# Three elementwise steps of a recurrence moved from VectorE to GpSimd, with the written order of all steps fitted anew

## The chip, the core and the metric

The program runs on one core of a Trainium2 chip. The core has five engines with a queue of instructions each: PE (TensorE, matmuls), DVE (VectorE), ACT (ScalarE), POOL (GpSimd) and SP (SyncE, which issues the DMAs here). An engine takes its own instructions in order; between engines there are only semaphores. The metric is the device time of one execution in microseconds (us).

## What is computed

The program is a whole network in one launch: a Fourier operator on 32 images, an attention block, a block of sliced attention, a recurrence, and a mixture of experts. The change is in the recurrence alone (`L1_attn` of the reference), which works on 32 sequences of T = 192 tokens with D = 64 channels:

```python
def step(S, inp):
    r_t, dec_t, k_t, v_t, kk_t, a_t = inp
    b_t = kk_t * a_t
    sa = jnp.einsum('bvk,bk->bv', S, -kk_t)
    S = S * dec_t[:, None, :] + sa[:, :, None] * b_t[:, None, :] + v_t[:, :, None] * k_t[:, None, :]
    o_t = jnp.einsum('bvk,bk->bv', S, r_t)
    return (S, o_t)
...
g = jax.nn.sigmoid(xg @ A_g) @ B_g
mu = jnp.mean(o, axis=-1, keepdims=True)
var = jnp.var(o, axis=-1, keepdims=True)
o = (o - mu) * jax.lax.rsqrt(var + EPS) * gn_w + gn_b
o = o + jnp.sum(r * k * r_k, axis=-1, keepdims=True) * v
return o * g @ W_o
```

Since the last line multiplies by the gate g, the kernel computes `(o - mu) * rsqrt(var + eps) * (g * gn_w) + (bonus * v + gn_b) * g`. So there are five elementwise steps behind the recurrence proper: scale the gate (g * gn_w), form the bonus (bonus * v + gn_b), gate the bonus (times g), multiply the normalised output by the scaled gate, add the gated bonus.

## The kernel before

**Tiling.** Two sequences share the 128 partitions and make a pair, n = 0 to 15. The 192 tokens of a pair are 3 chunks of 64. Almost every tile of a pair is 128 partitions by 192 elements of f32. Inside a chunk the token-to-token recurrence is solved with 64x64 matrices: a triangular matrix is inverted in five levels (`level_a`, `level_u`, `level_b`, `level_x`, `level_xt`), and then three chunks are run one after the other with the state S handed on (`right_side`, `copy_right`, `solve`, `copy_u`, `advance`, `keep_state`).

**Order.** Two pairs, an even one (tiles numbered 0) and an odd one (tiles numbered 1), are in flight at a time and make a turn; there are 8 turns. Each engine has a list of steps, each with a phase, and `staggered` (L711) writes the engine's instructions in the order of `100 * turn + 15.7 * (pair is odd) + phase`. The phases are no times that anything waits for: they set only which instruction stands before which in an engine's queue. Every step begins with the semaphore waits that it needs. A step that waits holds up all that is written behind it on that engine.

**The steps that the prediction speaks of**, with their lines in the profile:

- `normalise` L1822 (xn), `turn_x` L1830, `delta` L1845 (dl), `mix` L1853 (xm, four instructions), `project_a` L1861, `copy_proj` L1871 to L1875 (kk, K, R, nr), `project_b` L1884 and L1888: the input side of a pair.
- `keys_root` L1949 (a reciprocal) to `keys_decay` L1970 (bka), `matrices` L1977, the masks L2013 to L2031, the levels L2043 to L2071: the middle.
- `take_gate` L2089 and L2090 copies the gate g and the bonus factor out of PSUM. `scale_gate` L2098 makes gw, `add_bonus` L2104 makes bo, `gate_bonus` L2109 multiplies bo by g.
- `right_side` L2120, `copy_right` L2135 (rh), `solve` L2140, `copy_u` L2155 (us), `advance` L2163, `keep_state` L2173 and L2175 (S): the chunks.
- `norm_stats` L2185, `norm_mean` L2191, `norm_eps` L2196 on DVE, `norm_root` L2200 on POOL (rs), `norm_apply` L2205, `norm_gate` L2212, `norm_bonus` L2217 on DVE (all three write o), `turn_out` L2222 on PE, `copy_ot` L2227 on ACT, `project_out` L2232 on PE, `add_out` L2237 on DVE (into H): the output side.
- `first` and `norm` are two layer norms (`turn_norm`) of the result, in instructions of two pairs each: `centre` L1658 to L1662, `variance` L1672 and L1674 on DVE, a square on ACT, `root` L1679 on POOL, and for the first of them `scale` L1684 on DVE. They prepare the block that follows.

Counting is by semaphore: `gpre` counts the gate steps of a pair parity (three in a turn), `fin` counts apply, gate and bonus. The barrier behind the recurrence waits for every engine, POOL's roots included.

Of the kernel before, what the change touches and what calls it, by code (L numbers as in the profile page):

```python
# [11 lines left out]
ALU = mybir.AluOpType  # L12
# [663 lines left out]
D = 64  # L676
# [1013 lines left out]
def recurrence(nc, ctx, work, m, d, nth):  # L1690
# [3 lines left out]
    s = Names()  # L1694
# [544 lines left out]
    def with_index(f, j):  # L2239
# [8 lines left out]
                tensor=r([(-37.8, turn_x), (-15.4, project_a), (-8.6, project_b), (-4.4, second), (2.9, cumulate), (15.6, matrices),  # L2248
                          (18.5, tokmaj), (20.3, with_index(level_a, 0)), (22.5, with_index(level_b, 0)),
                          (25.4, with_index(level_a, 1)), (28.3, with_index(level_b, 1)), (30.8, with_index(level_a, 2)),  # L2250
                          (32, with_index(level_b, 2)), (34.7, with_index(level_a, 3)), (36.5, bonus),
                          (39.5, with_index(level_b, 3)), (42.7, with_index(level_a, 4)), (45.5, with_index(level_b, 4)),
                          (46.7, with_index(right_side, 0)), (48.3, with_index(solve, 0)), (51.7, with_index(advance, 0)),
                          (53.4, with_index(right_side, 1)), (56.9, with_index(solve, 1)), (59.7, with_index(advance, 1)),
                          (61.5, with_index(right_side, 2)), (63.1, with_index(solve, 2)), (64.3, with_index(advance, 2)),
                          (79.1, turn_out), (84, project_out)]),
# [221 lines left out]
```

## Time and profile before

| | us |
|---|---|
| median of 3 runs | 2323.57 (2317.78 to 2326.29) |
| the profiled execution | 2312.45 |
| its span | 2310.7 |
| the recurrence in it | 1612 to 2047 |
| PE busy over the span | 1883.0 (81%) |
| DVE busy | 1491.8 (65%) |
| ACT busy | 1058.7 (46%) |
| POOL busy | 162.4 (7%) |
| mean granted TensorE clock | 0.894 |

Busy time is the time in which at least one instruction of an engine runs. Instructions of DVE overlap a little: one is shown as 0.35 us long, but the next begins 0.27 us after it. The idle time that a row shows in brackets is the time for which the engine had nothing to run just before that row, with the engine and line whose instruction ended it. The granted clock is a share of TensorE's full speed of 2.4 GHz; it takes the values 1.0 and 0.5 (1.2 GHz), and what lies between is a mean over a stretch.

### The profile page before, as it was taken

To read this page: it belongs to the slowest core of one execution; us is meant where nothing else is said; L and a number is where in the kernel's file an instruction comes from. 1 tells how busy PE (TensorE), PEld (TensorE's weight loads), DVE (VectorE), ACT (ScalarE), POOL (GpSimd) and SP (SyncE) were. 2 spreads that over 40 slices of the span, in tenths; PEclk is the share of its full clock that TensorE was granted. 3 is DMA by queue.
4 is the path that set the end of the run, shared out by engine and by line. 5 is a ranking of instruction groups with operands and counts; after the bars stand their busy time and mean duration, and the time that the engine had idled before them with its cause. 6 is when DMAs were issued, how large, how long until landed. Compare 5 with 4: busy or idle time off the path is not lost. (4 is left out here: it accounts for less than half of the span.)

```text
span 2310.7 us, 67561 instructions
## 1 busy us (share of the span) xinstructions
PE 1883.0 (81%) x30239; PEld 1437.9 (62%) x30239; DVE 1491.8 (65%) x3290; ACT 1058.7 (46%) x1833; POOL 162.4 (7%) x106
## 2 busy tenths in 40 slices
PE   5699877898778987779938867886888888858996
PEld 3465665666656666666426656665776777746775
DVE  7656666566656666666544556775778888854543
ACT  5745766456655566555413324443334333312332
POOL 4000000000000000000010022221000000020000
PEclk8889989899888998889968979998989899957998
DMA  2100000100001000000030000000000000000001
GB/s 84 48 2 3 3 2 2 43 1 4 3 2 43 2 4 2 2 2 1 8 82 1 1 1 3 4 3 3 2 2 2 2 3 3 3 1 1 1 1 28
DMA packets 20632, 23.43 MB, mean 10 GB/s; under 512 B 16774, under 2 KB 18823, under 8 KB 19654
## 3 DMA queue, kind: packets, MB, share of 16 engines
q1 hardware_dynamic: 20344, 19.12, 3.0%
q8 instruction: 239, 3.92, 0.7%
q14 instruction: 49, 0.39, 0.1%
HBM read 17.01 MB, written 2.10 MB: 8 GB/s over the span
## 5 line engine op out<-in xcount | busy, mean ns | idle before, releaser
L573 ACT ACTIVATE fno_V<-ps,fno_wb_col 128x512 f32<-128x512 f32 x256 | 164.2, 687 | 211.8 <-DVE fno_XS L521 211.8
L521 DVE BATCH_NORM_STATS2 fno_XS<-ps 128x6 f32<-128x512 f32 x256 | 165.8, 689 | 132.9 <-PE ps L474 132.9
L322 DVE COPY fno_stage<-ps 128x512 f32<-128x512 f32 x200 | 137.7, 691 | 132.8 <-PE ps L229 128.1
L290 ACT ACTIVATE fno_XS<-ps 32x288 f32<-32x288 f32 x256 | 171.5, 670 | 44.5 <-PE ps L257 36.0
L287 DVE COPY fno_XS<-ps 32x288 f32<-32x288 f32 x256 | 171.7, 671 | 27.9 <-PE ps L257 17.9
L474 PEld LDWEIGHTS ps<-fno_iy,fno_XS 48*128 48x128 f32 x2048 | 124.5, 187 | 104.7 <-issue 104.7
L296 ACT ACTIVATE fno_V<-fno_V,fno_agg 128x512 f32<-128x512 f32 x192 | 148.3, 808 | 4.0 <-DVE fno_agg L557 2.6
L474 PE MATMUL ps<-fno_iy,fno_XS 48*128 48x128 f32 x2048 | 149.0, 285 | 0.0
L471 PE MATMUL ps<-fno_V,fno_conv 64*64 64x512 f32 x1024 | 140.4, 619 | 0.6
L229 PE MATMUL ps<-fno_ident,fno_V 128*128 128x128 f32 x768 | 135.4, 305 | 0.0
L250 PE MATMUL ps<-fno_ident,fno_stage 128*128 128x128 f32 x300 | 66.3, 362 | 79.7 <-DVE fno_XS L287 66.2
L240 PE MATMUL ps<-fno_fy,fno_stage 128*32 128x48 f32 x6400 | 117.6, 219 | 13.4 <-DVE fno_stage L322 7.2
L1583 PEld LDWEIGHTS ps<-weights,moe_ht 128*128 128x128 f32 x768 | 105.4, 193 | 31.8 <-issue 0.9
L240 PEld LDWEIGHTS ps<-fno_fy,fno_stage 128*32 128x32 f32 x6400 | 90.4, 117 | 53.2 <-issue 40.4
L1576 ACT ACTIVATE moe_ht<-ps 128x384 f32<-128x384 f32 x128 | 62.7, 490 | 131.1 <-PE ps L1571 131.1
L1571 PE MATMUL ps<-moe_XTA,weights 128*128 128x384 f32 x256 | 112.5, 522 | 7.2 <-DVE H L1566 7.2
L302 ACT ACTIVATE fno_stage<-ps 128x384 f32<-128x384 f32 x100 | 47.6, 479 | 134.8 <-PE ps L250 112.8
L409 DVE COPY fno_stage<-ps 32x192 f32<-32x192 f32 x192 | 91.1, 475 | 26.4 <-PE ps L400 20.5
L229 PEld LDWEIGHTS ps<-fno_ident,fno_V 128*128 128x128 f32 x768 | 96.7, 156 | 11.7 <-ACT fno_V L296 1.6
L250 PEld LDWEIGHTS ps<-fno_ident,fno_stage 128*128 128x128 f32 x300 | 44.9, 185 | 94.6 <-issue 89.6
L290 ACT ACTIVATE fno_stage<-ps 32x192 f32<-32x192 f32 (+1 forms) x193 | 93.7, 485 | 21.3 <-PE ps L400 16.7
L1583 PE MATMUL ps<-weights,moe_ht 128*128 128x64 f32 x768 | 101.3, 269 | 0.0
(377 smaller groups left out, 4004.5 us busy)
## 6 DMA issues: line engine op xcount, KB each, us to landing
fno_W<-in_modes SPq DMA_DIRECT2D x4, 2304.0 KB, 8.9
out<-H SPq DMA_DIRECT2D x6, 256.0 KB, 4.7
H<-in_txt SPq DMA_DIRECT2D x4, 256.0 KB, 5.2
fno_V<-in_grid SPq DMA_DIRECT2D x2, 336.0 KB
fno_XS<-in_x SPq DMA_DIRECT2D x1, 512.0 KB
fno_V<-in_lifts SPq DMA_DIRECT2D x1, 512.0 KB
image_tokens<-fno_XS SPq DMA_DIRECT2D x16, 32.0 KB
H<-image_tokens SPq DMA_DIRECT2D x2, 256.0 KB, 3.8
```

Source lines behind the costliest of these rows:

```text
L229: mm = pe.transpose(ps[:, t % 3, P * j:P * (j + 1)], source[:, q, piece], ident[:])
L240: mm = pe.matmul(ps[h, 3 + t // 2 % 2, c:c + 48], VB[t % 3][:, j, h], fy[:], start=True, stop=True)
L287: return op(dst, src)
L290: return nc.scalar.activation(dst, src, ACT.Copy)
L296: act.activation(v, v, ACT.Relu, bias=shift, scale=scale).then_inc(s_v, 1)
L322: nc.vector.tensor_copy(VB[t % 3].rearrange("p t n -> p (t n)"), ps[:, t % 3, :]).then_inc(s_vb, 1)
L471: pe.matmul(bank[e][HALVES[r ^ e], :], conv[h, h], V[h, 2 * p + e, 512 * s:512 * (s + 1)], start=True, stop=False, skip_group_check=True)
L474: mm = [pe.matmul(bank[e][:, P * j:P * (j + 1)], G2[64 * e:64 * e + HK, s, j, :], iy[64 * e:64 * e + HK, :], start=False, stop=True, skip_ ...
L521: nc.vector.bn_stats(stats[:, unit(p, s, e), :], ps[:, 4 + 2 * (s % 2) + e, :]).then_inc(s_st, 1)
L573: act.activation(V[:, 2 * p + e, 512 * s:512 * (s + 1)], ps[:, 4 + 2 * (s % 2) + e, :], ACT.Identity, bias=wb_col[:]).then_inc(s_vw, 1)
L1571: pe.matmul(hb(e)[:, 0:NC * P], w1[:, HID * e:HID * (e + 1)], pair(XTA, n, NC * P), start=True, stop=True).then_inc(s.hid, 1)
L1583: mm = pe.matmul(ps[:, 3 * k + c, D * e:D * (e + 1)], ht[e % 2][:, P * c:P * (c + 1)], w2[:, D * e:D * (e + 1)], start=True, stop=True)
```

## The change

`scale_gate`, `gate_bonus` and `norm_bonus` are issued on POOL instead of DVE. `norm_gate`, which stays on DVE, now waits for the third count of `gpre` and no longer for the first, since the two POOL steps and the DVE step `add_bonus` all count on it. In all four lists of steps nearly every phase is another number; the lag between the pairs (15.7) is the same. No semaphore, tile or buffer is added.

```diff
-    def scale_gate(dve, n, k):
-        dve.wait_ge(s.gate, n + 1)
-        nc.vector.tensor_tensor(gw[k][:], g[k][:], over(rowsb[:, 2 * D:3 * D]), ALU.mult).then_inc(gpre[k], 1)
+    def scale_gate(pool, n, k):
+        pool.wait_ge(s.gate, n + 1)
+        nc.gpsimd.tensor_tensor(gw[k][:], g[k][:], over(rowsb[:, 2 * D:3 * D]), ALU.mult).then_inc(gpre[k], 1)
...
-    def gate_bonus(dve, n, k):
-        dve.wait_ge(gpre[k], at_gate(n, 1))
-        nc.vector.tensor_tensor(bo[k][:], bo[k][:], g[k][:], ALU.mult).then_inc(gpre[k], 1)
+    def gate_bonus(pool, n, k):
+        pool.wait_ge(gpre[k], at_gate(n, 1))
+        nc.gpsimd.tensor_tensor(bo[k][:], bo[k][:], g[k][:], ALU.mult).then_inc(gpre[k], 1)
...
     def norm_gate(dve, n, k):
         dve.wait_ge(fin[k], at_norm(n, 0))
-        dve.wait_ge(gpre[k], at_gate(n, 0))
+        dve.wait_ge(gpre[k], at_gate(n, 2))
         nc.vector.tensor_tensor(o[k][:, :, 0:D], o[k][:, :, 0:D], gw[k][:], ALU.mult).then_inc(fin[k], 1)
 
-    def norm_bonus(dve, n, k):
-        dve.wait_ge(fin[k], at_norm(n, 1))
-        dve.wait_ge(gpre[k], at_gate(n, 2))
-        nc.vector.tensor_tensor(o[k][:, :, 0:D], o[k][:, :, 0:D], bo[k][:], ALU.add).then_inc(fin[k], 1)
+    def norm_bonus(pool, n, k):
+        pool.wait_ge(fin[k], at_norm(n, 1))
+        pool.wait_ge(gpre[k], at_gate(n, 2))
+        nc.gpsimd.tensor_tensor(o[k][:, :, 0:D], o[k][:, :, 0:D], bo[k][:], ALU.add).then_inc(fin[k], 1)
...
-                gpsimd=r([(71.1, norm_root), (138.6, first.root), (259.9, norm.root)]))
+                gpsimd=r([(38.7, scale_gate), (57.5, gate_bonus), (66.7, norm_root), (72, norm_bonus), (177.2, first.root),
+                          (453.3, norm.root)]))
```

What the tables do to the queues is seen at three places.

DVE, start of a turn, before: the even pair's output side (o0) beside the odd pair's last chunks (rh1, us1, S1) and the next even pair's input (dl0, xm0).

```order
L2205 TENSOR_SCALAR rw_o0<-ps,rw_mv0,rw_rs0 128x64 x3
L1684 TENSOR_TENSOR SQ<-XC,rstd 128x384
L2175 SCALAR_TENSOR_TENSOR rw_S1<-rw_S1,rw_ce1,ps 128x64
L2212 TENSOR_TENSOR rw_o0<-rw_o0,rw_gw0 128x3x64
L2135 TENSOR_SCALAR rw_rh1<-ps 128x64
L2217 TENSOR_TENSOR rw_o0<-rw_o0,rw_bo0 128x3x64
L2109 TENSOR_TENSOR rw_bo1<-rw_bo1,rw_g1 128x192
L1845 TENSOR_TENSOR rw_dl0<-rw_xf0 128x192
L2155 COPY rw_us1<-ps 128x64
```

After, the same place:

```order
L2205 TENSOR_SCALAR rw_o0<-ps,rw_mv0,rw_rs0 128x64 x3
L2175 SCALAR_TENSOR_TENSOR rw_S1<-rw_S1,rw_ce1,ps 128x64
L2212 TENSOR_TENSOR rw_o0<-rw_o0,rw_gw0 128x3x64
L2135 TENSOR_SCALAR rw_rh1<-ps 128x64
L1845 TENSOR_TENSOR rw_dl0<-rw_xf0 128x192
L1672 TENSOR_REDUCE ssq<-SQ 128x6
L1674 TENSOR_SCALAR var<-ssq 128x6
L2155 COPY rw_us1<-ps 128x64
L1853 SCALAR_TENSOR_TENSOR rw_xm0<-rw_dl0,weights,rw_xf0 128x192 x2
```

The layer norm's scale (L1684) no longer stands before S1, adding and gating the bonus are gone, and a variance (L1672, L1674) has come between dl0 and us1.

DVE, somewhat later in the turn, before: the odd pair's output side (o1) and the copies of the next even pair's projection (kk0 to nr0).

```order
L2205 TENSOR_SCALAR rw_o1<-ps,rw_mv1,rw_rs1 128x64 x3
L1871 TENSOR_SCALAR rw_kk0<-ps,weights 128x192
L1872 COPY rw_K0<-ps 128x192
L1873 COPY rw_R0<-ps 128x192
L1875 TENSOR_TENSOR rw_nr0<-rw_kk0 128x192
L2212 TENSOR_TENSOR rw_o1<-rw_o1,rw_gw1 128x3x64
L2217 TENSOR_TENSOR rw_o1<-rw_o1,rw_bo1 128x3x64
L1845 TENSOR_TENSOR rw_dl1<-rw_xf1 128x192
```

After:

```order
L2205 TENSOR_SCALAR rw_o1<-ps,rw_mv1,rw_rs1 128x64 x3
L2212 TENSOR_TENSOR rw_o1<-rw_o1,rw_gw1 128x3x64
L1871 TENSOR_SCALAR rw_kk0<-ps,weights 128x192
L1872 COPY rw_K0<-ps 128x192
L1873 COPY rw_R0<-ps 128x192
L1875 TENSOR_TENSOR rw_nr0<-rw_kk0 128x192
L1845 TENSOR_TENSOR rw_dl1<-rw_xf1 128x192
L1853 SCALAR_TENSOR_TENSOR rw_xm1<-rw_dl1,weights,rw_xf1 128x192 x2
```

The odd pair's gate now stands before the four copies instead of behind them, and its bonus is gone from the queue.

POOL, between turns, before: only roots.

```order
L1679 TENSOR_TENSOR rstd<-var,mhalf 128x6
L2200 TENSOR_TENSOR rw_rs0<-rw_ve0,rw_mh 128x3
L2200 TENSOR_TENSOR rw_rs1<-rw_ve1,rw_mh 128x3
L1679 TENSOR_TENSOR rstd<-var,mhalf 128x6
L2200 TENSOR_TENSOR rw_rs0<-rw_ve0,rw_mh 128x3
L1679 TENSOR_TENSOR rstd<-var,mhalf 128x6
```

After, one turn from the two scaled gates on:

```order
L2098 TENSOR_TENSOR rw_gw0<-rw_g0,weights 128x192
L2098 TENSOR_TENSOR rw_gw1<-rw_g1,weights 128x192
L2109 TENSOR_TENSOR rw_bo0<-rw_bo0,rw_g0 128x192
L2200 TENSOR_TENSOR rw_rs0<-rw_ve0,rw_mh 128x3
L2217 TENSOR_TENSOR rw_o0<-rw_o0,rw_bo0 128x3x64
L2109 TENSOR_TENSOR rw_bo1<-rw_bo1,rw_g1 128x192
L2200 TENSOR_TENSOR rw_rs1<-rw_ve1,rw_mh 128x3
L2217 TENSOR_TENSOR rw_o1<-rw_o1,rw_bo1 128x3x64
L1679 TENSOR_TENSOR rstd<-var,mhalf 128x6
```

All three moved steps of both pairs stand here, each root of the output side directly ahead of the addition of its pair; the odd pair's gated bonus is behind the even pair's addition. From the fifth turn on one more L1679 stands between rs0 and o0. At the end of the recurrence the last six instructions are L1679; before, the last three were.

## Rows read from the trace of the kernel before

**Rows 1.** Windows: us, busy us (instructions) of each engine, clock, DMA; the whole recurrence
```profile
1612.00:2047.00 435.00, 361.05 (x6736) 309.01 (x6736) 354.72 (x1222) 150.34 (x336) 35.14 (x33) 0.90 0.01 2
```

**Rows 2.** Windows, one turn each, from one even pair's root to the next; last, seven summed
```profile
1819.06:1871.47 52.41, 45.79 (x842) 39.25 (x842) 44.15 (x152) 18.73 (x42) 4.31 (x5) 0.90 0.01 2
...
1871.47:1921.74 50.27, 41.94 (x842) 35.60 (x842) 43.67 (x152) 18.80 (x42) 4.30 (x4) 1.00 0.01 2
...
sum 363.72, PE 312.36 PEld 267.41 DVE 305.09 ACT 130.56 POOL 27.57; mean PE 44.62 PEld 38.20 DVE 43.58 ACT 18.65 POOL 3.94
```

**Rows 3.** Waits of PE over those seven turns: us, times, longest
```profile
PE ps L1977 <- DVE rw_bka L1970: 10.2, 7, 1.5
...
PE ps L2120 <- DVE rw_S L2175: 6.3, 7, 1.0
...
PE ps L2222 <- DVE rw_o L2217: 3.8, 5, 1.1
```

**Rows 4.** Groups of instructions by line, DVE: busy us, mean ns, idle before
```profile
L2217 DVE TENSOR_TENSOR rw_o<-rw_o,rw_bo 128x192 f32<-128x192 f32 x16 | 5.7, 353 | 0.3
```

**Rows 5.** Timeline, start of the turn at 1819: start us, us, what, idle before
```profile
1820.70 0.55 DVE L1684 TENSOR_TENSOR SQ<-XC,rstd 128x384 f32<-128x384 f32 x1
...
1821.17 0.28 DVE L2175 SCALAR_TENSOR_TENSOR rw_S<-rw_S,rw_ce,ps 128x64 f32<-128x64 f32 x1
...
1821.50 0.33 PE L2120 MATMUL ps<-rw_S,rw_ar 64*64 64x64 f32 x4 [0.96 <-DVE rw_S L2175]
...
1822.02 0.35 DVE L2217 TENSOR_TENSOR rw_o<-rw_o,rw_bo 128x192 f32<-128x192 f32 x1
...
1822.29 0.35 DVE L2109 TENSOR_TENSOR rw_bo<-rw_bo,rw_g 128x192 f32<-128x192 f32 x1
```

**Rows 6.** Windows of 2 us there; the clock is the third number from the end
```profile
1820.00:1822.00 2.00, 1.04 (x28) 0.91 (x28) 1.83 (x7) 0.00 (x0) 1.19 (x1) 1.00 0.00 0
...
1822.00:1824.00 2.00, 2.00 (x27) 1.44 (x21) 2.00 (x9) 0.41 (x2) 0.00 (x0) 0.55 0.00 0
```

**Rows 7.** Timeline of the same turn, odd pair's first projection and its copy
```profile
1833.75 1.57 PE L1861 MATMUL ps<-rw_xm,weights 128*128 128x192 f32 x8
...
1835.59 0.41 DVE L1871 TENSOR_SCALAR rw_kk<-ps,weights 128x192 f32<-128x192 f32 x1
```

**Rows 8.** Timeline of the turn at 1871, odd pair's gate, bonus and turning
```profile
1880.56 0.35 DVE L2212 TENSOR_TENSOR rw_o<-rw_o,rw_gw 128x192 f32<-128x192 f32 x1
...
1880.94 0.36 DVE L2217 TENSOR_TENSOR rw_o<-rw_o,rw_bo 128x192 f32<-128x192 f32 x1
...
1881.36 0.54 PE L2222 MATMUL ps<-tok_ident,rw_o 128*65 128x128 f32 x3 [1.11 <-DVE rw_o L2217]
```

**Rows 9.** Groups of instructions by line, POOL, slices and recurrence
```profile
L1198 POOL TENSOR_TENSOR sl_w<-sl_w,sl_rec 128x1024 f32<-128x1024 f32 x24 | 45.9, 1914 | 150.1 <-DVE sl_rec L1192 150.1
...
L1679 POOL TENSOR_TENSOR rstd<-var,mhalf 128x6 f32<-128x6 f32 x24 | 32.0, 1334 | 219.2 <-DVE var L1674 219.2
...
L1060 POOL TENSOR_TENSOR H<-H,weights 128x3072 f32<-128x3072 f32 x1 | 5.6, 5622 | 9.8 <-PE ps L1167 9.8
```

**Rows 10.** Line L1144 (two SBUF inputs), ns min/median/max; then timeline, POOL and DVE at once
```profile
L1144 DVE TENSOR_TENSOR sl_xn<-XC,rstd x8: 541/546/1103, 1367.6 to 1552.7; 128x378 f32<-128x378 f32 x8
...
1386.26 4.07 POOL L1198 TENSOR_TENSOR sl_w<-sl_w,sl_rec 128x1024 f32<-128x1024 f32 x2 [2.64 <-DVE sl_rec L1192]
...
1387.46 1.10 DVE L1144 TENSOR_TENSOR sl_xn<-XC,rstd 128x378 f32<-128x378 f32 x1
```

**Rows 11.** Timeline of the tail, from the last pair's output to the last root
```profile
2037.91 0.35 DVE L2237 TENSOR_TENSOR H<-H,ps 128x192 f32<-128x192 f32 x1 [1.85 <-PE ps L2232]
...
2040.24 0.55 DVE L1672 TENSOR_REDUCE ssq<-SQ 128x6 f32<-128x384 f32 x1 [0.59 <-ACT SQ L1667]
...
2045.55 0.17 DVE L1674 TENSOR_SCALAR var<-ssq 128x6 f32<-128x6 f32 x1
...
2045.80 1.32 POOL L1679 TENSOR_TENSOR rstd<-var,mhalf 128x6 f32<-128x6 f32 x1 [2.11 <-DVE var L1674]
```

More of the change, by code:

```diff
@@ L2247, in recurrence @@
     return dict(sync=sync, zero=zero,
[L2248 to L2256, printed above, removed]
@@ L2274, in recurrence @@
-                gpsimd=r([(71.1, norm_root), (138.6, first.root), (259.9, norm.root)]))
+                tensor=r([(-40.5, turn_x), (-19.6, project_a), (-12.6, project_b), (-7.6, second), (-1.3, cumulate),
+                          (10.3, matrices), (12.1, tokmaj), (16.1, with_index(level_a, 0)), (19.9, with_index(level_b, 0)),
+                          (21.3, with_index(level_a, 1)), (22.3, with_index(level_b, 1)), (25.5, with_index(level_a, 2)),
+                          (27.7, with_index(level_b, 2)), (30.6, with_index(level_a, 3)), (30.8, bonus),
+                          (34.2, with_index(level_b, 3)), (36.1, with_index(level_a, 4)), (37, with_index(level_b, 4)),
+                          (39.8, with_index(right_side, 0)), (41.6, with_index(solve, 0)), (43.4, with_index(advance, 0)),
+                          (47.2, with_index(right_side, 1)), (51.5, with_index(solve, 1)), (52.4, with_index(advance, 1)),
+                          (53.7, with_index(right_side, 2)), (55.5, with_index(solve, 2)), (58.6, with_index(advance, 2)),
+                          (73.5, turn_out), (79, project_out)]),
@@ new lines, in recurrence @@
+                scalar=r([(-31.4, copy_xf), (-14.6, copy_za), (-11.3, copy_v), (-3.8, sigmoids), (-1.5, finish_decay), (-0.5, root),
+                          (1.7, decays), (16.4, copy_tokmaj), (20.8, with_index(level_x, 0)), (23.8, with_index(level_x, 1)),
+                          (28.9, with_index(level_x, 2)), (35.9, with_index(level_x, 3)), (73.8, copy_ot),
+                          (110.2, first.square_step), (294.1, norm.square_step)]),
+                vector=r([(-104.4, normalise), (-28.9, delta), (-26, with_index(mix, 0)), (-22.9, with_index(mix, 1)),
+                          (-13.8, copy_proj), (-5, rates), (-1.2, keys_norm), (3.8, keys_root), (3.81, keys_scale), (7.2, keys_k),
+                          (8.2, keys_b), (8.5, keys_decay), (10.2, keys_last), (15.4, mask_first), (15.6, mask_eye),
+                          (17.1, mask_levels), (18, with_index(level_u, 0)), (20.3, with_index(level_xt, 0)),
+                          (21.9, with_index(level_u, 1)), (25, with_index(level_xt, 1)), (26.3, with_index(level_u, 2)),
+                          (27.1, mask_k), (31.5, with_index(level_xt, 2)), (32.8, with_index(level_u, 3)),
+                          (34.8, with_index(level_xt, 3)), (35.3, take_gate), (36.4, with_index(level_u, 4)),
+                          (37.8, with_index(level_xt, 4)), (40.3, with_index(copy_right, 0)), (43.2, with_index(copy_u, 0)),
+                          (46.4, with_index(keep_state, 0)), (50, with_index(copy_right, 1)), (50.2, add_bonus),
+                          (51.7, with_index(copy_u, 1)), (52.8, with_index(keep_state, 1)), (54.5, with_index(copy_right, 2)),
+                          (57, with_index(copy_u, 2)), (61.4, norm_stats), (63.1, norm_mean), (64.5, norm_eps), (67.7, norm_apply),
+                          (68.8, norm_gate), (83.3, add_out), (97.3, first.centre), (156.7, first.variance), (181.1, first.scale),
+                          (276.2, norm.centre), (296.8, norm.variance)], prep),
```

17 lines of the change are left out of this document (removed).

## Prediction

> **What bounds the kernel now.** I read the stage first. The recurrence holds 435 of 2310.7 us; in it PE is busy 361 us (83%), DVE 355 (82%), POOL 35 [rows 1]. No engine is full and two are nearly so; the change can only touch this stage. Then one turn at a time: seven turns take 363.72 us together, 51.96 each. One of them, with the clock at 1.00 throughout, takes 50.27, the one before it, at a mean clock of 0.90, takes 52.41 [rows 2]. So a turn is two things: a pattern of waits that repeats, and a clock that sometimes falls.
>
> The pattern is in PE's waits [rows 3]. It waits for the keys (L1977 for bka) in each of the seven turns, 10.2 us together; for the state (L2120 for S1) in each, 6.3 us; at `turn_out` (L2222 for o) 3.8 us, most of it in three turns with 1.1 us each, the turns that start at full clock. In between DVE waits for PE. The end of a turn is therefore set in turns by PE and by DVE, and an instruction taken from DVE is worth its time only where PE waits for DVE next.
>
> **What the change removes.** Three instructions of each of 16 pairs, 48; the row of the bonus, 353 ns, stands for the three lines [rows 4]. In DVE's queue one of them costs less than that: in the row of the turn at 1819 the bonus starts at 1822.02 and the next at 1822.29 [rows 5], so 0.27 us. 48 x 0.27 = 13.0 us, 1.6 per turn, is the most that the removal alone can give.
>
> **Where it lies on the path.** Four places.
>
> (a) Start of a turn. S1 stands behind the layer norm's scale L1684, which holds DVE from 1820.70 to 1821.17, and PE sits idle 0.96 us for S1 [rows 5]. In the new order L1684 is behind, so S1 is 0.47 earlier. Between rh1 and us1 the old order has bonus, gated bonus and dl (3 x 0.27 = 0.81); the new one has dl and a variance, which by the tail's rows is 0.55 and 0.17 [rows 11], so with their overlap about 0.97 together. At low clock PE takes longer than that to reach `advance` and the 0.47 stands; at full clock PE is there at once, us1 becomes what is late, 0.16 of the 0.47 goes back, and the rest goes to the mixing (xm0), now cut in two by the statistics. I take 0.47 for the turns with a low start, 0 for those with a full one.
>
> (b) The odd output. The odd pair's gate and bonus stood behind four copies. In the turn at 1871 the gate starts at 1880.56, the bonus at 1880.94, PE waits 1.11 us for them [rows 8]. Now the gate is ahead of the copies and the bonus runs on POOL beside them: the 1.1 us wait goes. What is late next is the odd mixing xm1: gate, bonus and an xn leave its path (3 x 0.27), a centre of the layer norm (L1658 to L1662, about 1.27 by the durations of its like in rows 11, twice 0.55 and 0.17) has been put into its middle, so it ends 0.46 later while PE comes 1.1 earlier. I take back 0.45. Net 0.65, in three turns.
>
> (c) The odd pair's copy kk1 starts at 1835.59, but its projection's last matmul ended at 1833.75 + 1.57 = 1835.32 [rows 7]: DVE was 0.27 late. With two instructions fewer ahead of it DVE is on time: 0.27 in every turn.
>
> (d) The keys. The layer norm's centre and an xn stood between kk0 and the keys and are put behind them, so the wait at L1977 (1.5 us, each turn) nearly vanishes. I count nothing for it: DVE has the same work before the first level's U0 whatever the order, even a variance of 0.65 more, so PE waits later what it does not wait here. The scaled gates and the even gated bonus were among levels and chunks where PE is full; nothing either.
>
> Low-start turns: 0.47 + 0.27 = 0.74, four times, 3.0. Full-start turns: 0.65 + 0.27 = 0.92, three times, 2.8. The eighth, last turn has (a) alone: 0.5. Together 6.3 us.
>
> **What the change adds.** POOL's price for 128x192 is not in the trace. From 128x1024 at 1914 ns and 128x3072 at 5622 ns [rows 9] it is 1.81 ns per element and about 0.06 fixed: 0.41 us. The bounds are 0.35, DVE's own, and 1.33, what a power of six columns takes there [rows 9]. I take 0.41, by the row of the same kind of operation. POOL's load is 48 x 0.41 = 20 us on top of 35 of 435, so it is no bound. From the fifth turn on a second root, 1.33 us, stands ahead of the even addition. Without cover it would cost 4 x 1.33 = 5 us; but DVE's three applies, S1 and the gate run meanwhile, which the addition must wait for anyway, so I take 0. At `turn_out` of the even pair PE has a right side and a solve to do after S1, over 1 us, which hides 0.41 plus two hand-overs.
>
> In the tail nothing hides. From the last H at 2037.91 to the last root's end at 2045.80 + 1.32 [rows 11] the path is layer norm only. The new order puts a variance before the last centre and another before the very last one, each 0.55 and a small one, 0.65 together: +1.3. The last addition on POOL instead of DVE: +0.2. Of the six roots now at the end, the ones that are early run while DVE works. So +1.5.
>
> **The shared read path.** While POOL ran two of its 128x1024 multiplications, DVE's L1144, both inputs in SBUF, took 1.10 us against a median of 0.546, and the two POOL instructions took 4.07 against 2 x 1.91 [rows 9, 10]: each held the other up. Most DVE instructions near the moved steps read PSUM, but dl0 and xm0 behind the even gate have two SBUF inputs. I take this as a wait of 0 to 0.4 us per turn at dl0, and inside the terms above. The Trainium skill says it as a rule (SBUF — State Buffer, "Who interferes with whom"): a DVE instruction with two SBUF inputs and a GpSimd instruction that reads SBUF exclude each other for the whole instruction. By that rule the waits are whole POOL instructions, and the rival below is what it would come to; the row above agrees with it.
>
> **Sum.** -6.3 + 1.5 = -4.8. The profiled execution would go from 2312.45 to 2307.7. It lay 11.1 under the median of the runs shown, so I predict 2323.57 - 4.8 = 2318.8, say 2319 us.
>
> **Rivals.**
> The clock. At the start of the turn at 1819 PE is busy 1.04 of 2 us while it waits for S1, and the clock is at 0.55 in the next 2 us [rows 6]; the turn at 1871 begins with the same waits and keeps 1.00. So these turns are on the edge, and 0.5 to 1 us less idle may keep the clock up. Were all seven turns like the one of 50.27 us, that would give 363.72 - 351.9 = 11.8 us more: 2319 - 12 = 2307, and with a keys' wait that really goes, to 2302. Against it: (d) gathers idle time in one place, and the turns differ without any change.
> The gain is hidden. If PE paces every turn (its 83% speak for it, its waits of 20 us in rows 3 against), only the tail's 1.5 is left: 2325.
> The lock, the slower side. If each of the 48 POOL instructions stops DVE as in rows 10, by 1.10 - 0.546 = 0.55 us, that costs 26.6 us against 13.0 removed: +13.6, with the tail +15, 2339. It decides from 24 of the 48 on. For it: back-to-back DVE work at the even gate, where POOL's two instructions follow each other. Against: at the scaled gates DVE mostly has a PSUM input.
> That the moved steps don't leave DVE is excluded by the order.
>
> **Chances.** Forecast (2319) 0.38, clock (2307 and below) 0.32, hidden (2325) 0.16, lock (2339) 0.14. A measurement of this kernel tells about 0.5%, 11.6 us, from no change. Faster by more: the clock case and the forecast's edge, 0.36. Slower by more: 0.14. Within: 0.50. The forecast's own range is 2312 to 2326; with the others 2302 to 2334.
>
> **What would show it.** In the new profile: L2098, L2109 and L2217 on POOL, 16 each, near 0.41 us; DVE busy in the stage down by 12 to 13 us; the wait L2120 for S1 down from 0.96 to about 0.5; no 1.1 us wait at L2222; the wait at L1977 gone and longer ones at L2043 and L2060; the tail 1.5 us longer; a low-clock turn near 51.7 and a full one near 49.4. L1845 or L1853 clearly over their 0.35 us would be the lock. The prediction is wrong if turns at full clock are not shorter than 50, if the mean clock of the turns moves by more than 0.03, or if removing the keys' wait shortens a turn by itself.

## The result, and the profile after

| | before | after |
|---|---|---|
| median of 6 runs, us | 2323.1 (2317.3 to 2326.3) | 2344.0 (2337.0 to 2348.5) |
| the profiled execution, us | 2312.45 | 2345.9 |
| the recurrence in it, us | 435 | 460.8 |
| seven turns, us | 363.7 | 385.7 |
| from the first turn's even root to the last root, us | 369.5 | 390.8 |

The changed kernel is slower: ratio 1.009, 95% interval 1.0069 to 1.0111. The forecast was 2319 us with a range to 2334, so both the size and the sign were wrong. The profiled execution of after came late to the recurrence already (1619 instead of 1612 us), in code that is the same in both; that is not the change. From the first root to the last it takes 21.2 us more, and the medians differ by 20.9.

The first view of after is its stage and turns. Columns: us; busy us and instructions of PE, PEld, DVE, ACT and POOL; granted clock; DMA.

```profile
1619.20:2080.00 460.80, 365.99 (x6736) 312.58 (x6736) 350.04 (x1174) 149.73 (x336) 63.75 (x81) 0.89 0.01 2
...
1836.79:1891.62 54.83, 44.31 (x842) 37.70 (x842) 43.38 (x146) 18.68 (x43) 6.54 (x10) 0.94 0.01 2
...
sum 385.66, PE 318.31 PEld 271.82 DVE 299.19 ACT 129.61 POOL 48.30; mean PE 45.47 PEld 38.83 DVE 42.74 ACT 18.52 POOL 6.90
```

Against [rows 1, 2]: a turn takes 55.10 us on average where it took 51.96. DVE has 48 instructions fewer and PE exactly as many as before, and yet six of the seven turns are longer than the same turn of before (the second is not: 52.6 against 53.3). No turn of after is at full clock throughout; of before one was.

Cut each turn in two, and it shows where. The cut is DVE's L2027, which masks the even pair's levels. "Ends" is from the even root to there: output side, input side, keys. "Middle" is from there to the next even root: levels and chunks. Means of seven turns: ends 25.68 before and 25.38 after, middle 26.28 before and 29.72 after. By these means, which mix turns at either clock, all of the loss is in the middle. The two halves of a turn that has full clock in both, before:

```profile
1871.47:1896.04 24.57, 19.91 (x260) 16.21 (x262) 22.84 (x78) 12.52 (x27) 2.98 (x3) 1.00 0.01 2
...
1896.04:1921.74 25.70, 22.03 (x590) 19.39 (x586) 20.83 (x75) 6.28 (x15) 1.32 (x1) 1.00 0.01 3
```

and of after a middle with its usual spell at the low clock, and the ends of the next turn, which have full clock:

```profile
1862.16:1891.62 29.46, 23.83 (x588) 21.42 (x584) 19.69 (x68) 4.51 (x13) 1.74 (x4) 0.88 0.01 3
...
1891.62:1916.94 25.32, 20.48 (x260) 16.27 (x262) 23.59 (x80) 14.16 (x31) 6.09 (x7) 1.00 0.01 1
```

At full clock even the ends are not shorter but 0.75 us longer (25.32 against 24.57). That their mean is 0.3 shorter is the clock: before, four of seven turns began at the low level, after only two.

Why the ends are not shorter stands in DVE's queue ahead of the masks, here in after (columns: start, duration, what):

```profile
1855.78 0.35 DVE L1970 TENSOR_TENSOR rw_bka<-rw_k,rw_ci 128x192 f32<-128x192 f32 x1
...
1858.04 0.54 DVE L1672 TENSOR_REDUCE ssq<-SQ 128x6 f32<-128x384 f32 x1
...
1858.68 0.55 DVE L1658 TENSOR_REDUCE msum<-H 128x6 f32<-128x384 f32 x1
...
1860.23 0.35 DVE L2013 TENSOR_TENSOR rw_X<-ps,weights 128x192 f32<-128x192 f32 x1
```

The last key (bka) starts 18.99 us after the root at 1836.79; before, in the turn at full clock, it is 20.50. But the first mask (L2013) follows 4.45 us later, before only 2.16, because an xn, a variance and a centre of the layer norms now stand between the two. In the old order both variances of a turn stood in the middle; in the new one they stand in the ends. The second turn of after, in which the second layer norm has not begun (one centre and one variance fewer), has ends of 23.90 us at full clock:

```profile
1728.56:1752.46 23.90, 20.34 (x260) 16.27 (x262) 21.93 (x75) 13.12 (x29) 4.81 (x6) 1.00 0.01 2
```

PE's waits over the seven turns of after: us, times, longest.

```profile
PE ps L2060 <- DVE rw_U L2048: 12.9, 21, 1.0
PE ps L2043 <- DVE rw_XT L2020: 12.8, 7, 2.1
PE ps L2043 <- ACT rw_X L2067: 10.8, 27, 0.4
PE ps L2140 <- DVE rw_rh L2135: 10.2, 28, 0.5
...
PE ps L2161 <- DVE rw_us L2155: 4.2, 6, 0.7
PE ps L2120 <- DVE rw_S L2175: 3.4, 7, 0.5
```

Against [rows 3], the wait for the keys at L1977 is gone and one of 12.8 us at the first level (L2043 for XT) has come, a little longer than the 10.2 that it replaces. The wait for S is down from 6.3 to 3.4 and the one at `turn_out` is gone: at these two places the ends did what was forecast. The largest wait, for U at L2060, was 13.7 us before and is no news. But `level_a` waits for X 27 times, `solve` for rh 28 times and `advance` for us 6 times. In the trace of before the first two were 14 times (6.0 us) and 7 times (2.3 us). All waits of PE in the middle come to 3.1 us a turn before and 5.3 after.

What that is can be seen on PE late in the middle. Columns: start, duration, what, then the idle time ahead of it and who ended it.

```profile
1878.73 0.33 PE L2060 MATMUL ps<-rw_U,rw_XT 64*64 64x64 f32 x4 [0.46 <-DVE rw_U L2048]
...
1881.70 0.33 PE L2161 MATMUL ps<-rw_us,rw_bkt 64*64 64x64 f32 x4 [0.70 <-DVE rw_us L2155]
...
1888.73 0.33 PE L2140 MATMUL ps<-rw_rh,rw_XT 64*64 64x64 f32 x4 [0.47 <-DVE rw_rh L2135]
```

Each of these is the second of two PE steps with only a copy of DVE between them: `level_a` then `level_b`, `solve` then `advance`, `right_side` then `solve`. Before, a step of the other pair stood between the two and PE worked through the copy. In the refitted table three such pairs of steps have come to stand next to each other: `level_a 4` at 36.1 and `level_b 4` at 37 ahead of the odd pair's `level_a 1`, `solve 0` at 41.6 and `advance 0` at 43.4 (the odd pair's `level_b 2` has the same 43.4, and the lower pair goes first), `right_side 2` at 53.7 and `solve 2` at 55.5.

The second thing is the clock. The start of the middle on PE:

```profile
1858.84 0.93 PE L1930 MATMUL ps<-weights,rw_wt 64*128 64x128 f32 x6
1861.83 0.56 PE L2043 MATMUL ps<-rw_X,rw_lv 64*64 64x64 f32 x12 [2.06 <-DVE rw_XT L2020]
1863.42 0.33 PE L2060 MATMUL ps<-rw_U,rw_XT 64*64 64x64 f32 x4 [1.03 <-DVE rw_U L2048]
...
1866.13 0.48 PE L2060 MATMUL ps<-rw_U,rw_XT 64*64 64x64 f32 x4 [0.46 <-DVE rw_U L2048]
```

and windows of the same stretch, PE's busy time first and the granted clock third from the end:

```profile
1860.00:1862.00 2.00, 0.17 (x5) 0.17 (x7) 1.97 (x8) 1.97 (x4) 0.00 (x0) 1.00 0.00 0
1862.00:1864.00 2.00, 0.97 (x31) 0.84 (x31) 2.00 (x4) 0.85 (x3) 0.00 (x0) 1.00 0.00 0
1864.00:1866.00 2.00, 1.24 (x24) 0.91 (x20) 1.54 (x5) 0.33 (x1) 0.00 (x0) 0.56 0.00 0
1866.00:1868.00 2.00, 1.55 (x24) 1.36 (x24) 1.90 (x8) 0.28 (x2) 0.00 (x0) 0.50 0.00 0
```

PE is busy 0.17 and 0.97 of 2 us, and then the clock falls from 2.4 to 1.2 GHz; the same four matmuls that took 0.33 us take 0.48. Added up over windows of 1 us, the clock is at the low level for 2.9 us of the middle of a turn before, and for 8.0 us after; in the ends 4.4 and 2.2.

### The profile page after: what moved, and what is told of

Read it like the earlier page. It is cut to its first block and busy times, and to the rows that moved or that the text cites. A ratio compares the mean times of both kernels' runs of the same rounds, so it can differ in the third digit from the quotient of the medians.

```text
span 2344.1 us, 67561 instructions
## 1 busy us (share of the span) xinstructions
PE 1898.0 (81%) x30239; PEld 1449.1 (62%) x30239; DVE 1487.8 (63%) x3242; ACT 1058.2 (45%) x1833; POOL 190.5 (8%) x154
## 5 line engine op out<-in xcount | busy, mean ns | idle before, releaser
L240 PE MATMUL ps<-fno_fy,fno_stage 128*32 128x48 f32 x6400 | 117.8, 219 | 13.4 <-DVE fno_stage L322 7.2
L240 PEld LDWEIGHTS ps<-fno_fy,fno_stage 128*32 128x32 f32 x6400 | 90.5, 117 | 53.3 <-issue 40.5
L409 DVE COPY fno_stage<-ps 32x192 f32<-32x192 f32 x192 | 91.2, 475 | 26.9 <-PE ps L400 21.0
```

Source lines behind the costliest of these rows:

```text
L240: mm = pe.matmul(ps[h, 3 + t // 2 % 2, c:c + 48], VB[t % 3][:, j, h], fy[:], start=True, stop=True)
```

## The experiments

Two theories stood against each other at first: O, the new order of levels and chunks costs the time; L, the moved steps cost it, by GpSimd's durations and the shared read path. Later ones: P, steps that hang together stand next to each other on PE; C, no single place but order or clock as a whole; K, PE's clock, which falls after sparse stretches. Every kernel was timed beside the kernel before on the same chip; "ratio" is against that. The table has them all; per turn are means of seven turns in the one profiled execution.

| kernel | median us | ratio, 95% interval | ends | middle | low clock, us a turn |
|---|---|---|---|---|---|
| before | 2321 to 2324 | 1 | 25.7 | 26.3 | 7.3 |
| after | 2344.0 | 1.0090 [1.0069, 1.0111] | 25.4 | 29.7 | 10.2 |
| move only | 2324.5 | 0.9999 [0.9977, 1.0021] | 26.0 | 26.8 | 8.8 |
| order only | 2356.8 | 1.0124 [1.0095, 1.0152] | 26.4 | 30.2 | 13.7 |
| new ends, old middle | 2362.1 | 1.0168 [1.0121, 1.0216] | 29.3 | 28.2 | 18.0 |
| old ends, new middle | 2374.0 | 1.0197 [1.0165, 1.0228] | 28.4 | 30.4 | 13.6 |
| one pair parted | 2337.8 | 1.0084 [1.0053, 1.0115] | 25.0 | 29.4 | 11.2 |
| three pairs parted | 2334.3 | 1.0057 [1.0029, 1.0086] | 25.6 | 28.4 | 13.1 |
| and turn_x moved | 2333.7 | 1.0036 [1.0009, 1.0064] | 26.0 | 28.0 | 13.1 |
| pairs joined in the old order | 2334.9 | 1.0055 [1.0023, 1.0086] | 27.2 | 27.4 | 7.8 |
| turn_x early, old order | 2320.6 | 0.9980 [0.9950, 1.0010] | 25.4 | 26.3 | 5.3 |
| fills in the old order, moved | 2316.2 | 0.9967 [0.9940, 0.9993] | 24.9 | 26.1 | 2.0 |
| fill in the changed kernel | 2332.3 | 1.0039 [1.0020, 1.0059] | 25.3 | 28.2 | 4.9 |
| fill and pairs parted | 2314.7 | 0.9968 [0.9941, 0.9994] | 25.2 | 26.0 | 4.4 |
| the same, steps on VectorE | 2315.6 | 0.9978 [0.9950, 1.0005] | 25.8 | 25.6 | 3.4 |
| before, with fills | 2312.3 | 0.9946 [0.9921, 0.9971] | 24.5 | 26.4 | 2.9 |
| two fills and pairs parted | 2310.5 | 0.9957 [0.9933, 0.9982] | 24.9 | 25.4 | 1.5 |

### The two parts of the change apart

Move only: the steps on GpSimd, the phases of before.

```diff
-                gpsimd=r([(71.1, norm_root), (138.6, first.root), (259.9, norm.root)]))
+                gpsimd=r([(43.4, scale_gate), (63, gate_bonus), (71.1, norm_root), (78.5, norm_bonus), (138.6, first.root),
+                          (259.9, norm.root)]))
```

> The three steps on GpSimd, every step at the place in the order that it had before (norm_gate waits for the third gate step, as in the changed kernel). Theory O, the new order of the levels and chunks is what costs: 2312 to 2324, against 2323 of before and 2344 of the changed kernel, and a turn near 51.5 us. Theory L, the steps on GpSimd cost (0.57 to 0.64 us each, and a held-up DVE instruction beside them): 2338 to 2346, a turn near 55.

Order only: the changed kernel's tables, with the three steps on VectorE at the phases that they have there on GpSimd.

```diff
-                gpsimd=r([(38.7, scale_gate), (57.5, gate_bonus), (66.7, norm_root), (72, norm_bonus), (177.2, first.root),
+                gpsimd=r([(66.7, norm_root), (177.2, first.root),
```

> The new order, with the three steps back on DVE at the places in it that they have on GpSimd. Theory O: 2344 to 2356, as slow as the changed kernel or slower by up to the 13 us of DVE time. Theory L: 2316 to 2326, as before.

Moving alone makes no difference that the times can show, and the order alone costs 29 us by the ratio, 33 by the medians. Theory L falls as the cause of the loss. Once the new order is there, moving may even take 8 to 13 us back (1.0124 to 1.0090), but the intervals of the two still meet. The gain of 4.8 us that was forecast does not show in move only either. Why is in PE's waits of that kernel:

```profile
PE ps L2222 <- POOL rw_o L2217: 6.4, 6, 1.6
```

In [rows 3] the longest wait at L2222 was 1.1 us; now it is 1.6. In the old order PE waits for exactly the moved addition: at full clock the ends take 25.04 us instead of 24.57.

### Halves exchanged

New ends, old middle: the changed kernel, with the phases of levels, chunks, bonus, mask_k, take_gate, add_bonus and turn_x as before, less 4.3, on all engines (as an example the chunks' start on PE).

```diff
-(39.8, with_index(right_side, 0)), (41.6, with_index(solve, 0)), (43.4, with_index(advance, 0)),
+(42.4, with_index(right_side, 0)), (44, with_index(solve, 0)), (47.4, with_index(advance, 0)),
```

> The changed kernel, with the levels, chunks, turn_x, take_gate, add_bonus, bonus and mask_k at their old phases less 4.3, so that they stand among each other as before; the rest of the new order. Theory O: the stretch from the even pair's first level to the next turn's start goes from 28.6 back to about 25 us, time 2312 to 2326 (the state of the odd pair has come behind two other instructions at the seam, which may cost 0.5 us a turn). Theory L: 2340 to 2346.

Old ends, new middle: the reverse, on the basis of move only, phases of after plus 4.3.

```diff
-(46.7, with_index(right_side, 0)), (48.3, with_index(solve, 0)), (51.7, with_index(advance, 0)),
+(44.1, with_index(right_side, 0)), (45.9, with_index(solve, 0)), (47.7, with_index(advance, 0)),
```

> The three steps on GpSimd, the old order outside, and the levels, chunks, turn_x, take_gate, add_bonus, bonus and mask_k at their new phases plus 4.3. Theory O: 2338 to 2352, the loss is in that stretch. Theory L: like e1.

Both missed what was expected by theory O, the first by over 30 us and the second by over 20. The reason in the first is the seam. The two halves of one table overlap in time with halves of the neighbouring turn, and a shift by a constant puts the odd pair's last copies behind other steps. PE's waits of the first, over seven turns:

```profile
PE ps L2161 <- DVE rw_us L2155: 15.6, 14, 2.0
```

That wait had been 4.2 us in after. The middle did come down (29.7 to 28.2), the ends went up by 3.9. The second shows the new middle at 30.4 us on old ends too, but it has a seam as well. So these two speak for O and settle nothing; single phases had to be moved.

### Single pairs of steps

One pair parted: the changed kernel, one number.

```diff
-(43.4, with_index(advance, 0))
+(43.5, with_index(advance, 0))
```

> The changed kernel with one number moved (advance of chunk 0 on TensorE from 43.4 to 43.5), so that the odd tile's level_b 2 stands between solve 0 and advance 0, as it did before. Theory P (pairs that hang together stand next to each other on TensorE): the wait for rw_us of 0.6 us a turn at L2161 goes, with up to 1.1 us of what follows it, in 8 turns: 2335 to 2340 us. Theory C (the turns are longer by the clock or by the order as a whole, not by single pairs): 2344 within its interval, and the wait turns up elsewhere.

Three pairs parted:

```diff
-(37, with_index(level_b, 4)) ... (43.4, with_index(advance, 0)) ... (55.5, with_index(solve, 2))
+(37.5, with_index(level_b, 4)) ... (43.5, with_index(advance, 0)) ... (55.6, with_index(solve, 2))
```

> The changed kernel with three numbers moved on TensorE, so that a step of the other tile stands between level_a 4 and level_b 4, between solve 0 and advance 0, and between right_side 2 and solve 2. Theory P: nearly all of the 3.4 us a turn between the first U0 and the next root comes back, 2318 to 2326 us, and the TensorE waits for rw_X, rw_rh and rw_us fall from 3.0 us a turn there to about 1. Theory C: 2340 to 2348 us, the stretch stays at 29 to 30 us.

And turn_x moved, in addition:

```diff
-(-40.5, turn_x)
+(-45.5, turn_x)
```

> As the kernel with three pairs parted, and turn_x of the next tile moved from behind the odd tile's advance 0 to behind right_side 2 (-40.5 to -45.5), which parts right_side 2 and solve 2 of the odd tile too. Theory P: another 0.3 to 0.5 us a turn, 2314 to 2323 us. Theory C: as the three pairs, within 2 us.

Pairs joined in the old order, on the basis of move only (`level_b 1` is moved by a hair to stay behind `level_b 4`):

```diff
-(-37.8, turn_x) ... (28.3, with_index(level_b, 1)) ... (45.5, with_index(level_b, 4)) ... (51.7, with_index(advance, 0)) ... (63.1, with_index(solve, 2))
+(-32, turn_x) ... (28.32, with_index(level_b, 1)) ... (44.01, with_index(level_b, 4)) ... (48.7, with_index(advance, 0)) ... (61.6, with_index(solve, 2))
```

> The reverse: three steps on GpSimd in the order of before (2324.5 us), and only TensorE's level_b 4, advance 0, solve 2 and turn_x moved so that the pairs stand next to each other as in the changed kernel; the other engines keep the order of before. Theory P: 2 to 3.4 us a turn more between the first U0 and the next root, 2340 to 2352 us. Theory C: 2322 to 2328 us.

One pair alone cannot be told from the changed kernel. With all pairs parted and `turn_x` moved the ratio goes from 1.0090 to 1.0036, and the intervals no longer meet. Joined in the old order they cost 10 to 13 us, from 0.9999 to 1.0055, though part of it stands in the ends. So P holds, in both directions, but in the times it has only about half of the price that was expected of it. At full clock the price is plainer: the middle with joined pairs takes 26.9 to 27.1 us in six of the seven turns, where that of move only takes 25.4. In the ends the low level lasts 6.8 us a turn instead of 4.4, which is the part that stands there. PE's waits of the kernel with turn_x moved:

```profile
PE ps L2043 <- DVE rw_XT L2020: 12.8, 7, 2.1
PE ps L2060 <- DVE rw_U L2048: 10.3, 14, 1.0
...
PE ps L2140 <- DVE rw_rh L2135: 2.3, 7, 0.3
```

In the middle PE now waits 2.9 us a turn, less than before (3.1), and yet the middle takes 28.0 us against 26.3. PE is busy there for longer with the same matmuls. What is left is no wait: it is the clock, low for 13.1 us a turn.

### The clock

Idle PE time was filled with matmuls of the identity by itself whose results nobody reads, into columns that are free then. The function, and where the changed kernel calls it:

```diff
+    def fill(pe, k, pairs):
+        for h in (half(0), half(1)) * pairs:
+            pe.matmul(bank(k, 1)[h, 448:512], eye[h], eye[h], start=True, stop=True, skip_group_check=True)
+
     def level_a(pe, n, k, j):
         if j == 0:
+            if k == 0:
+                fill(pe, 1, 14)
             pe.wait_ge(masked[k], at_mask(n, 1))
```

> The changed kernel (2344 us) with 14 pairs of matmuls (1.6 us) that nobody reads ahead of the even tile's level_a 0, where TensorE waits 2.06 us for rw_XT. Theory K: the low spell behind the first U0 (8.0 us a turn) gets shorter or goes; as the matmuls there run at half clock for it, 1 to 3 us a turn come back: 2322 to 2337 us. Theory P alone: 2344 to 2348 us.

The same in the kernel with the pairs parted and turn_x moved:

> The changed kernel with its pairs parted and turn_x moved (2333.7 us), and the same 14 pairs of matmuls ahead of the even tile's level_a 0. Theories P and K together: pairs give back what they gave, the clock the rest, 2308 to 2322 us. P alone: 2333 to 2338 us.

In the old order, steps moved, the fills stand ahead of two other waits:

```diff
     def matrices(pe, n, k):
+        if k == 0:
+            fill(pe, k, 12)
         pe.wait_ge(keys[k], at_key(n, 5))
...
         else:
+            if k == 1 and c == 2:
+                fill(pe, k, 7)
             pe.wait_ge(chunk_dve[k], at_dve(n, c - 1, 2))
```

> Three steps on GpSimd in the order of before, with idle TensorE time filled by matmuls whose results nobody reads: 7 pairs (0.8 us) ahead of the wait for rw_S in the odd tile's right_side 2, and 12 pairs (1.4 us) ahead of the even tile's wait for rw_bka at L1977. Theory K (what is left of the difference is TensorE's clock, which falls after sparse stretches): the low spells of 4.4 us a turn at the ends and 4.4 us in the middle become fewer, 2308 to 2318 us. Theory P alone (only the waits between neighbours count): nothing is won, 2324 to 2330 us.

And without fills, one phase of the old order (`turn_x` from -37.8 to -38.6), so that work which is there anyway stands in the wait for S:

> Three steps on GpSimd in the order of before (2324.5 us), and turn_x moved by 0.8 units, from behind right_side 2 to ahead of it on TensorE, so that its 12 transposes (0.52 us) stand in the wait of 0.96 us for rw_S at L2120 instead of behind it. If a wait counts only by its length: 0.4 to 0.5 us a turn less, 2320 to 2322 us. If the clock's fall at the turn's start comes from this sparse stretch: fewer low starts, up to 2314 us. If neither, 2324 us.

The kernel with 14 pairs more of matmuls (28 calls, 56 instructions in the trace) at each of eight places is 12 us faster than the changed one (1.0039 [1.0020, 1.0059] against 1.0090). In its timeline the fill stands in the wait (its matmuls are L2036, and lines below it are shifted by 6), and a turn at full clock can be read:

```profile
1853.15 0.93 PE L1930 MATMUL ps<-weights,rw_wt 64*128 64x128 f32 x6
1854.01 1.85 PE L2036 MATMUL ps<-weights 64*64 64x64 f32 x56
1856.14 0.56 PE L2049 MATMUL ps<-rw_X,rw_lv 64*64 64x64 f32 x12 [0.28 <-DVE rw_XT L2020]
```

```profile
1831.10:1883.69 52.59, 43.85 (x898) 37.24 (x898) 43.18 (x146) 18.66 (x43) 6.53 (x9) 1.00 0.01 3
...
1856.47:1883.69 27.22, 21.59 (x589) 19.26 (x584) 19.49 (x68) 4.50 (x13) 1.73 (x3) 1.00 0.01 3
```

The wait for XT was 2.06 us and is 0.28. `level_a` itself begins no earlier: 2.99 us after L1930 in both kernels, since DVE sets it. So nothing was won at this place; all the gain is that the clock stays: the middle takes 27.22 us where the same middle with a low spell took 29.46, 2.24 less. The Trainium skill (TensorE: Matmul & The Clock Gate, section "Terms") takes the throttled time times one half as the penalty; the spell in the middle at 1862 lasts 6.8 us in windows of 1 us, which by that would be an estimated 3.4. The trace has 2.24, as part of a low spell is spent waiting for DVE and ACT, whose instructions take as long at either level (L2027, for one, 0.945 to 0.948 us in all sixteen pairs of after).

With fill and parted pairs together, the middle at full clock is

```profile
1692.65:1717.71 25.06, 21.88 (x594) 19.46 (x590) 19.50 (x68) 5.24 (x14) 1.74 (x3) 1.00 0.01 3
```

so the joined pairs cost 27.22 - 25.06 = 2.16 us a turn by themselves, 17 us in eight turns. This kernel has `turn_x` moved too; by the first middles of the two kernels without a fill, 27.48 and 27.39 us with the same low time, that is 0.1 of it. Without the fill, parting them had brought only 10 to 13 us, as the low time grew from 10.2 to 13.1 us a turn at the same time. The kernel is at 0.9968 [0.9941, 0.9994], 0.3% faster than before. Theories P and K both hold and add up: this was expected at 2308 to 2322 us and measured 2314.7. `turn_x` early brought the low time from 8.8 to 5.3 us in the profile, its gain of 4 us is inside the interval. The fills in the old order bring move only from 0.9999 to 0.9967, and these intervals still meet; low time falls from 8.8 to 2.0 us a turn.

### What the move itself is worth

The fills make turns comparable, so the move could be priced at last. Steps on VectorE in the repaired new order, the fill kept:

```diff
-                gpsimd=r([(38.7, scale_gate), (57.5, gate_bonus), (66.7, norm_root), (72, norm_bonus), ...
+                gpsimd=r([(66.7, norm_root), ...
```

> As the kernel with pairs parted and 14 pairs of fill matmuls (2314.7 us), with the three steps back on VectorE at the same places of the order. If the move is what counts in the new order (VectorE's place behind advance and before the next tile's keys is tight): 0.5 to 1.5 us a turn more at full clock, 2319 to 2328 us. If the move is worth nothing, as in the old order: 2312 to 2317 us, and a turn at full clock stays at 48.5 to 49.0 us.

The kernel before, with nothing but the two fills of the old order:

> The kernel before, steps on VectorE, with 7 pairs of fill matmuls ahead of the wait for rw_S and 12 pairs ahead of the wait for rw_bka, as in the fill of the old order with the steps moved (2316.2 us, a turn at full clock 49.8 to 50.5 us). If the move is worth 0.4 us a turn: a turn at full clock 50.3 us and 2316 to 2321 us. If nothing: the same as that kernel within 2 us. If the clock did not matter: 2322 us.

The repaired new order with a second fill:

```diff
         else:
+            if k == 1 and c == 2:
+                fill(pe, k, 4)
             pe.wait_ge(chunk_dve[k], at_dve(n, c - 1, 2))
```

> As the kernel with pairs parted and 14 pairs of fill matmuls (2314.7 us), with 4 more pairs (0.5 us) ahead of the odd tile's wait for rw_S. If the low spells left at the turn's start come from that sparse stretch: they go, 2307 to 2313 us. If not: 2313 to 2317 us.

One turn at full clock of each, in the windows view. First the old order, steps on VectorE (before, with fills), then steps on GpSimd (fills in the old order):

```profile
1820.45:1870.39 49.94, 44.37 (x918) 37.98 (x918) 43.80 (x152) 18.82 (x42) 4.32 (x5) 1.00 0.01 2
```

```profile
1824.91:1875.39 50.48, 44.19 (x918) 37.92 (x918) 43.31 (x146) 18.82 (x42) 8.19 (x11) 1.00 0.01 3
```

and the repaired new order, on VectorE and on GpSimd (two fills):

```profile
1819.51:1870.52 51.01, 43.74 (x898) 37.25 (x898) 44.56 (x152) 18.68 (x42) 2.99 (x4) 1.00 0.01 3
```

```profile
1916.51:1966.90 50.39, 44.50 (x914) 37.75 (x914) 43.09 (x146) 18.55 (x42) 7.82 (x10) 1.00 0.01 3
```

Turns at full clock from the second on: in the old order 50.3, 49.9, 50.3 on VectorE (turns 2, 4, 6) and 50.5, 50.5, 50.8, 50.2 on GpSimd (turns 3, 4, 6, 7). The two that are at full clock in both, 4 and 6, are 0.5 us longer on GpSimd, so there the move costs that much. In the new order it is 51.0, 51.0 on VectorE (3, 4) and 49.05, 50.4, 50.4, 50.1 on GpSimd (2, 3, 6, 7); turn 2 lacks the second layer norm, and turn 3, which is in both, gives 0.6. The second fill is in only one of these two; with the first fill alone, in turns 4 and 6, the ends are the same 25.4 and 25.3 us, against 25.8 on VectorE. Where the old order loses is the odd output. Before, with fills:

```profile
1829.56 0.35 DVE L2220 TENSOR_TENSOR rw_o<-rw_o,rw_gw 128x192 f32<-128x192 f32 x1
1829.95 0.36 DVE L2225 TENSOR_TENSOR rw_o<-rw_o,rw_bo 128x192 f32<-128x192 f32 x1
1830.36 0.30 PEld L2230 LDWEIGHTS ps<-tok_ident,rw_o 128*65 128x65 f32 x3 [1.42 <-DVE rw_o L2225]
```

Fills in the old order, steps moved:

```profile
1833.90 0.35 DVE L2220 TENSOR_TENSOR rw_o<-rw_o,rw_gw 128x192 f32<-128x192 f32 x1
1834.33 0.89 POOL L2225 TENSOR_TENSOR rw_o<-rw_o,rw_bo 128x192 f32<-128x192 f32 x1 [2.35 <-DVE rw_o L2220]
1835.27 0.30 PEld L2230 LDWEIGHTS ps<-tok_ident,rw_o 128*65 128x65 f32 x3 [1.87 <-POOL rw_o L2225]
```

From the gate's start to PE it is 0.80 us on one engine and 1.37 over two: a hand-over, and an addition of 0.89 us instead of 0.36.

The median times of the last three kernels cannot tell VectorE from GpSimd: 0.9978, 0.9946 and 0.9957 have intervals that overlap. Two of the three times did not come as expected: the new order on VectorE is at 2315.6 us, where 2319 or more was expected if a turn is 0.5 us or more longer, and before with fills is at 2312.3, below all that was expected of it. The second fill (2310.5 against 2314.7) cannot be told from the first alone either. The times depend on how many low spells a run has, too. What they do tell is that two of them, before with fills and two fills with parted pairs, are faster than both kernels of this case: than the one before by 0.4 to 0.5%, some 10 to 13 us.

## Why the prediction was wrong

The sum of the loss, per turn. A turn at full clock takes 50.27 us before [rows 2] and 52.59 in the changed kernel with a fill: +2.3, of it 1.5 in the middle and 0.8 in the ends. The low clock adds 51.96 - 50.27 = 1.7 before and 55.10 - 52.59 = 2.5 after: +0.8. Together 3.1 us in each turn, 22 in seven.

The step that failed is in (d), where the levels and chunks, "where PE is full", were counted as "nothing either". That looked only at the three steps that were taken out of this stretch. The refitted table also rearranges the stretch's own steps on PE, and of this the prediction said nothing, in the sum or as a rival. PE was full there because of how two pairs alternate. Three places where the alternation was lost cost some 2.1 us a turn at full clock, 17 us in eight turns. That could have been read from the two orders alone: `solve` is followed directly by its own `advance`, and DVE's `copy_u` must come between the two.

Point by point:

- (a) The wait for S was forecast to fall from 0.96 to about 0.5 us: it is 0.48. (b) The wait at L2222 is gone, by the gate's new place: in the old order the move alone made it longer, 1.6 us, and in order only, with nothing moved, it comes in two turns instead of five. So the 0.65 for (b) were owed to the order, not to the move.
- (c) was not measured by itself.
- (d) The first half held: the wait at L1977 (1.5 us) is gone and one of 2.1 at L2043 has come, so PE waits later what it does not wait earlier. What was not seen is what a wait in that place does. It joins the wait of 1.03 us for U0, and behind the two the clock falls, in every middle. The prediction had weighed against the rival of the clock that "(d) gathers idle time in one place", and took from it only that the gain might not come, not that it could turn into a loss.
- Together (a) to (c) were to give some 0.8 us a turn. At full clock the ends are 0.75 longer instead, though they now hold the variances that stood in the middle; the whole turn of the repaired order, 50.39 against 50.27 and 49.94, says it more fairly: nothing gained. Here two terms for the layer norms were sized too small. From the second turn of after to the fourth, both with ends at full clock, one centre and one variance come in. The centre, put into the odd mixing, makes the odd pair's matmuls on za (L1901) 0.85 us later, where (b) took back 0.45 and in three turns only. The variance, ahead of the even masks, makes these another 0.6 later, and that (d) counted as nothing.
- GpSimd's price was forecast at 0.41 us:

```profile
L2109 POOL TENSOR_TENSOR rw_bo<-rw_bo,rw_g 128x192 f32<-128x192 f32 x16 | 10.2, 641 | 0.0
L2098 POOL TENSOR_TENSOR rw_gw<-rw_g,weights 128x192 f32<-128x192 f32 x16 | 9.4, 590 | 326.6 <-DVE rw_bon L2090 326.6
L2217 POOL TENSOR_TENSOR rw_o<-rw_o,rw_bo 128x192 f32<-128x192 f32 x16 | 9.1, 569 | 17.1 <-DVE rw_o L2212 16.6
```

  It is 0.57 to 0.64, inside the bounds (0.35 to 1.33). The fixed part worked out from [rows 9] was too small by some 0.2 us, if 1.81 ns per element holds.
- The lock was taken as 0 to 0.4 us a turn at dl0. The start of a turn, after:

```profile
1839.11 0.57 POOL L2217 TENSOR_TENSOR rw_o<-rw_o,rw_bo 128x192 f32<-128x192 f32 x1 [1.46 <-DVE rw_o L2212]
...
1839.29 0.60 DVE L1845 TENSOR_TENSOR rw_dl<-rw_xf 128x192 f32<-128x192 f32 x1
...
1839.63 0.71 POOL L2109 TENSOR_TENSOR rw_bo<-rw_bo,rw_g 128x192 f32<-128x192 f32 x1
```

  dl0 takes 0.60 us instead of 0.35, and POOL's second instruction 0.71 instead of 0.59. So 0.25 on DVE, at one place of a turn; in the mean of the stage L1845 goes from 0.35 to 0.44 us, and all other lines of DVE keep theirs within 0.01. The rule cited in the prediction (the Trainium skill, SBUF — State Buffer, "Who interferes with whom") would hold dl0 up until the addition has ended at 1839.68, by this an estimated 0.39 us: the trace agrees that the two hold each other up, and has less of it. The rival that made it 0.55 us for all 48 is refuted by this and by move only, which is not slower than before.
- The tail: from the last H to the last root's end it was 9.21 us [rows 11] and is 10.28, +1.1; from the last L2200 (2032.29 before, 2063.95 after) 14.83 and 16.17, +1.3. Forecast +1.5. That step was right.
- DVE's busy time in the stage was to go down by 12 to 13 us and goes from 354.7 to 350.0. The sum of the durations did fall by 13.4 us; the busy time fell less, as the instructions that are left overlap less.
- The rivals: "hidden" (2325) meets the time of move only, 2324.5, but by luck: that kernel lacks the longer tail, and its ends are longer for the wait at L2222. The clock came in, with the opposite sign. None of the rivals on the slower side named the order.

What stays open: why the ends begin at the low level more often when the pairs are joined in the old order, and why of turns with the same order and the same waits one has a low spell and the next has none. The layer norms' places were not moved by themselves; that they take what the ends gained is read from traces, not from an experiment.

## What to carry to other kernels

Where two independent strands alternate on an in-order engine, compare the orders for pairs of steps that hang together by another engine's copy: each such pair that comes to stand next to each other makes the engine wait for the copy, here 0.3 to 0.7 us, and it costs them in each turn even though no step was added. Read the whole refitted order, not only the lines of the moved steps, and price the two parts of a change apart. And look at what a wait joins: two waits in one place can lower the clock of the 7 to 10 us behind them, which here cost as much again as the wait; a fill with idle matmuls, or work put ahead of the wait, gave it back.

## What was not expected of the hardware

Twenty-eight matmuls (14 pairs) of no use in each turn, 1.85 us of PE in a wait of 2.06, make the kernel 12 us faster over eight turns, because the clock stays at 2.4 GHz: low time fell from 10.2 to 4.9 us a turn. In the kernel before, untouched but for fills at two waits, it fell from 7.3 to 2.9, and the time by 0.5%. A GpSimd addition of 128x192 takes 0.57 us alone, and 0.89 at the odd output, while DVE runs dl1 and xn1 with both inputs in SBUF.
